# V by halves of its heads, scores and mix between the V matmuls of the second half, and a tiled layout of the transposed rows

## The chip, the cores and the metric

The kernel runs on the 8 cores of one Trainium2 chip, each with its own tokens and with no traffic between them. The metric is the device time in microseconds (us) of the slowest core.

## The reference, cut to what matters

One layer over x of 4 x 2048 tokens of 2048 features: a layer norm, an attention without softmax, and a feed-forward net whose SiLU scales the attention's result. Features of a query or key are the sine and cosine of a random projection of the normalised, rotated head. Note that the sum over heads is inside one token: `kv` adds over the 16 heads of a position, not over positions.

```python
xn = _layernorm(x)
q = xn @ Wq.T + bq            # 16 heads of 128
k = xn @ Wk.T + bk            # 8 heads, each used twice
v = xn @ Wv.T + bv            # 8 heads, each used twice
q, k = rope(q), rope(k)
qp, kp = features(q), features(k)                 # sin | cos of a projection, 128 each
kv = einsum('bhsf,bhsd->bsfd', kp, v)             # over the heads of one token
out = einsum('bhsf,bsfd->bhsd', qp, kv) 
s = out.reshape(b, s, 2048) @ Wo.T + bo
g = silu(fwht(silu(xn @ W1.T) * (xn @ W3.T)) @ W2.T)
x = x + s * g
```

## The kernel before

Each core has 1024 tokens for the attention (XATT) and 1024 for the feed-forward net (XFFN). Its program is five hand-written instruction streams, one for each engine, with semaphores between them; nothing is scheduled by a tool, so the order of each stream is the order of its Python code.

TensorE's stream (`tensor_program`) goes in steps `gs`. Steps 0 to 47 are `project`, one head of K or Q by 512 tokens in 16 matmuls, with `norm2`, `rotate` and `spread` of earlier units between them, and transposes (`fill`) of token rows into XNTA (attention) and XNTF (feed-forward). Steps 48 to 63 are `value(v)`: 16 matmuls of V for 128 tokens (`tt`) and 512 of the 1024 columns (`hf`, that is 4 of the 8 heads). Both halves of a `tt` follow each other: `tt, hf = divmod(v, 2)`.

V has to change its layout, since `mix` contracts over the heads of a token. VectorE adds the bias into one of four tiles VT (`value_add`, L751), SyncE stores it to a tensor in HBM, VD (L248), waits for the landing of both halves of a `tt` (L252), and gathers it back into VS with one DMA for each head, eight for a `tt` (L254). The semaphore `d_vs[tt]` counts these gathers.

When all V matmuls are done, the 32 pairs follow. Pair p is 32 of the 1024 tokens as two groups of 16. `scores(p)` (L456) multiplies K by Q, two matmuls of 256 columns into bank 0, 1, 4 or 5; VectorE multiplies by a mask into one of three tiles AM (L792, the tiles are called QB in rows); `mix(p)` (L471) multiplies V by it into bank 6, 7, 2 or 3, after `d_vs[p // 4]`; ScalarE copies the result into MIXT (L645). MIXT has the same memory as XNTA, and pair p writes within elements 1024 * (p // 2) to 1024 * (p // 2) + 1023 of it. The output projection (L513) starts when all 32 pairs are in MIXT.

GpSimd loads the weights, as a DMA of 1 MB in HBM that lands as 512 KB of bf16, into a ring of eight slots (`load(n)`, L321): n from 0 to 23 is K and Q, 24 to 31 is V, 32 to 47 Wo, then W1 and W3, then W2. A slot is loaded again when its reader is done. For V and Wo this is:

```python
        g.wait_ge(s_pj, NSTEP)
        for n in range(N_WO, N_WO + 8):
            load(n)
```

`s_pj` counts the steps, so all eight first loads of Wo are issued behind the last V matmul. Loads on GpSimd are one DMA queue (q0 in the page), SyncE's stores and gathers another (q1).

Of the kernel before, what the change touches and what calls it, by code (L numbers as in the profile page):

```python
# [11 lines left out]
ALU = mybir.AluOpType  # L12
# [20 lines left out]
ATT_FILL_STEP = {3: 4, 4: 5, 6: 6, 7: 7}  # L33
NPAIR = 32
NWO = 32
NUP = NA * 2
# [5 lines left out]
def unit(u):  # L42

    b, x = divmod(u, 8)
    return b, x, (b // 2) * 8 + x, b % 2


# [12 lines left out]
def build_program():  # L60
# [105 lines left out]
    QB = [sb(f"QB{i}", [128, 512], BF16, actx) for i in range(3)]  # L166
    AM = QB
    SQ = [sb(f"SQ{i}", [128, 512], BF16, actx) for i in range(2)]
    QC = [sb(f"QC{i}", [128, 512], BF16, actx) for i in range(2)]
    QS = [sb(f"QS{i}", [128, 512], BF16, actx) for i in range(2)]  # L170
    PF = [sb(f"PF{i}", [128, 512], F32, actx) for i in range(2)]
    TF = sb("TF", [128, 512], F32, actx)
# [56 lines left out]
    def sync_program(sp):  # L229
# [13 lines left out]
        sp.wait_ge(s_xn, 16)  # L243
        for tt in range(8):
            for hf in range(2):
                v = tt * 2 + hf
                sp.wait_ge(s_va, v + 1)
                sp.dma_start(bass.AP(VD, tt * 128 * 1024 + hf * 512, [[1024, 128], [1, 512]]),  # L248
                             VT[v % 4][:, :]).then_inc(d_v[v % 4], 16)
            for hf in range(2):  # L250
                v = tt * 2 + hf
                sp.wait_ge(d_v[v % 4], 16 * (v // 4 + 1))  # L252
            for j in range(HK):
                sp.dma_start(bass.AP(VS, j * 16 * 64 * 128 + tt * 8 * 128, [[64 * 128, 16], [128, 8], [1, 128]]),  # L254
                             bass.AP(VD, tt * 8 * 16384 + j * 128, [[1024, 16], [16384, 8], [1, 128]])
                             ).then_inc(d_vs[tt], 16)
# [40 lines left out]
    def pool_program(g):  # L297
# [49 lines left out]
        for gs in range(NSTEP):  # L347
            if 1 <= gs <= NUNIT:
                b, x, n, c = unit(gs - 1)
                if c == 1:  # L350
                    g.wait_ge(s_pj, gs)
                    load(n + RING)
            if 16 <= gs < 48 and gs % 4 == 0:
                rstd(8 + (gs - 16) // 4)
            if gs == 50:
                g.wait_ge(s_tr, 32)
                g.dma_start(BOB[:, :], bass.AP(BOD, 0, [[0, 128], [1, DM]])).then_inc(d_bo, 16)
        g.wait_ge(s_pj, NSTEP)
        for n in range(N_WO, N_WO + 8):
            load(n)  # L360
# [12 lines left out]
    def tensor_program(t):  # L373
# [17 lines left out]
        def project(u):  # L391
            b, x, n, c = unit(u)
            if u == 0:
                t.wait_ge(s_tc, 8)
            if u == 8:
                t.wait_ge(s_tc, 16)
            t.wait_ge(*w_landed(n))
            if u >= 2:
                t.wait_ge(s_sq, u - 1)
            for k in range(NK):  # L400
                ins = t.matmul(P[2 + u % 2][:, :], wslot(n, k * 128, 128),  # L401
                               XNTA[:, k * TOK + c * 512:k * TOK + c * 512 + 512],
                               start=(k == 0), stop=(k == NK - 1))
            ins.then_inc(s_pj, 1)

        def value(v):
            tt, hf = divmod(v, 2)
            gs = NUNIT + v
# [4 lines left out]
            for k in range(NK):  # L413
                n = N_V + hf * 4 + k // 4
                if tt == 0 and k % 4 == 0:
                    t.wait_ge(*w_landed(n))
                ins = t.matmul(P[2 + gs % 2][:, :], XNTA[:, k * TOK + tt * 128:k * TOK + tt * 128 + 128],  # L417
                               wslot(n, (k % 4) * 512, 512), start=(k == 0), stop=(k == NK - 1))
            ins.then_inc(s_pj, 1)

# [28 lines left out]

        def scores(p):  # L450
            if p >= 4:
                t.wait_ge(s_am, p - 3)
# [9 lines left out]
        def mix(p):  # L462
            t.wait_ge(s_am, p + 1)
            if p % 4 == 0:
                t.wait_ge(d_vs[p // 4], 16 * HK)
            if p >= 4:
                t.wait_ge(s_me, p - 3)
            bank = P[(6, 7, 2, 3)[p % 4]]
            for j in range(2):
                gr = 2 * p + j  # L470
                ins = t.matmul(bank[:, j * 256:(j + 1) * 256], VS[:, gr * 128:(gr + 1) * 128],  # L471
                               AM[p % 3][:, j * 256:(j + 1) * 256], start=True, stop=True)
# [112 lines left out]
    def scalar_program(a):  # L585
        def copy_fill(tile, half):
            f = tile * 2 + half
            dst, col = (XNTA, tile * 128) if tile < 8 else (XNTF, (tile - 8) * 128)
            bank = PT[f % 2] if f < 16 else PT[0]
            a.wait_ge(s_tr, f + 1)  # L590
            a.copy(free(dst, half * 8 * TOK + col, (TOK, 8), (1, 128), row=NK * TOK),  # L591
                   free(bank, 0, (128, 8), (1, 128), row=1024)).then_inc(s_tc, 1)

# [31 lines left out]
        for tile in range(4):  # L625
            copy_fill(tile, 0)
            copy_fill(tile, 1)
        for gs in range(NUNIT + 13):
            if 0 <= gs - 1 < NUNIT:
# [13 lines left out]
        for p in range(NPAIR):  # L643
            a.wait_ge(s_mx, p + 1)
            a.copy(free(MIXT, p // 2 * 1024 + p % 2 * 32, (16, 2), (64, 16), (1, 16), row=64 * 256),  # L645
                   free(P[(6, 7, 2, 3)[p % 4]], 0, (256, 2), (16, 16), (1, 16), row=512)).then_inc(s_me, 1)

# [26 lines left out]
    def vector_program(v):  # L674
# [69 lines left out]
        def value_add(i):  # L744
            tt, hf = divmod(i, 2)
            if i == 0:
# [13 lines left out]
        v.wait_ge(d_cst32, 32)  # L760
        for gs in range(NSTEP + 1):
            if 3 <= gs < 7:
# [16 lines left out]
            if 0 <= y < NUNIT:  # L779
                remain(y)  # L780
            if u >= NUNIT:
                value_add(u - NUNIT)
            if 16 <= gs < 48 and gs % 4 == 0:
# [4 lines left out]
        for p in range(NPAIR):  # L788
            v.wait_ge(s_sc, p + 1)
            if p >= 3:  # L790
                v.wait_ge(s_mx, p - 2)
            v.tensor_tensor(free(AM[p % 3], 0, (256, 2), (1, 256), row=512),  # L792
                            free(P[(0, 1, 4, 5)[p % 4]], 0, (256, 2), (1, 256), row=512),
                            free(MASK, 0, (0, 2), (1, 256), row=256), op=ALU.mult).then_inc(s_am, 1)

# [192 lines left out]
```

## Time and profile before

| | us |
|---|---|
| median of 3 runs | 1849.05 |
| lowest and highest | 1848.96, 1851.92 |
| the profiled execution | 1850.91 |
| its span, slowest core (core 4) | 1849.4 |
| spans of the eight cores | 1841.4 to 1849.4 |
| mean granted TensorE clock, all cores | 0.989 to 0.992 |

The span reaches from the first to the last instruction of a core; the execution's time is 1.5 us more. All rows are of core 4 and count time from its first instruction. In a row of the timeline, the first number is the start, the second the duration of the merged instructions, and the bracket at the end tells how long the engine was idle and what ended it. Rows of `SPq` are DMA issues of SyncE, and their duration is that of the issue, not of the transfer.

### The profile page before, as it was taken

To read this page: it belongs to the slowest core of one execution; us is meant where nothing else is said; L and a number is where in the kernel's file an instruction comes from. 1 tells how busy PE (TensorE), PEld (TensorE's weight loads), DVE (VectorE), ACT (ScalarE), POOL (GpSimd) and SP (SyncE) were. 2 spreads that over 40 slices of the span, in tenths; PEclk is the share of its full clock that TensorE was granted. 3 is DMA by queue.
4 is the path that set the end of the run, shared out by engine and by line. 5 is a ranking of instruction groups with operands and counts; after the bars stand their busy time and mean duration, and the time that the engine had idled before them with its cause. 6 is when DMAs were issued, how large, how long until landed. Compare 5 with 4: busy or idle time off the path is not lost.

```text
span 1849.4 us, 22740 instructions; the slowest of 8 cores (1841.4 to 1849.4 us)
## 1 busy us (share of the span) xinstructions
PE 1767.0 (96%) x8220; PEld 812.1 (44%) x8384; DVE 705.6 (38%) x1144; ACT 339.8 (18%) x563; POOL 149.8 (8%) x287
## 2 busy tenths in 40 slices
PE   4899999599999999999999999999998999999997
PEld 2444444244444444444444444444443444444443
DVE  4578875312112221423114231241328353453532
ACT  2566751300011111111111111111110010000101
POOL 2201000000000000000000000000000000000000
PEclk9999999799999999999999999999999999999999
DMA  9746363647645544554455444544457567494711
GB/s 222 149 85 137 78 104 76 102 85 126 105 69 80 79 70 69 79 80 70 69 79 81 70 69 78 80 71 68 77 81 141 91 134 139 81 182 80 149 45 57
DMA packets 68796, 175.04 MB, mean 95 GB/s; under 512 B 16720, under 2 KB 27216, under 8 KB 66640
## 3 DMA queue, kind: packets, MB, share of 16 engines
q0 software_dynamic: 36144, 127.42, 44.0%
q1 hardware_dynamic: 32544, 46.17, 8.9%
q8 instruction: 70, 1.15, 0.3%
q14 instruction: 38, 0.31, 0.1%
HBM read 286.28 MB, written 14.68 MB: 163 GB/s over the span
## 4 chain that ended last, share of the span: by engine, by line
PE 89%; DMA 4%; DVE 3%; issue 2%; ACT 1%; SPq 1%; POOL 0%; DVEq 0%; ACTq 0%; POOLq 0%
PE p L541 48%; PE p L553 23%; PE p L401 7%; PE p L513 6%; PE p L417 2%; PE p L525 1%; DMA VD<-VT 1%; DVE NM L738 1%; DMA W<-WKQ 1%; DMA QX<-XATT 1%; PE pt L387 0%; DVE U L820 0%; PE p L447 0%; PE p L428 0%; PE p L436 0%
## 5 line engine op out<-in xcount | busy, mean ns | idle before, releaser
L541 PE MATMUL p<-XNTF,W 128*128 128x512 bf16 x4015 | 899.5, 379 | 4.3
L541 PEld LDWEIGHTS p<-XNTF,W 128*128 128x128 bf16 x4096 | 400.8, 98 | 483.2
L809 DVE TENSOR_TENSOR U<-SIL,p 128x512 bf16<-128x512 bf16 x128 | 88.1, 688 | 679.2 <-PE p L541 656.7
L553 PE MATMUL p<-W2Ta,U 128*128 128x512 bf16 x1506 | 334.7, 380 | 7.9 <-DVE W2Ta L843 6.3
L657 ACT ACTIVATE SIL<-p 128x512 bf16<-128x512 f32 x128 | 76.4, 597 | 886.4 <-PE p L541 868.3
L553 PEld LDWEIGHTS p<-W2Ta,U 128*128 128x128 bf16 x1536 | 150.4, 98 | 189.6 <-issue 10.0
L401 PE MATMUL p<-XNTA,W 128*128 128x512 bf16 x751 | 174.7, 383 | 4.6 <-ACT XNTA L591 2.0
L321 POOL DMA_DIRECT2D W<-W x128 | 67.9, 531 | 839.9 <-PE p L541 746.0
L553 PE MATMUL p<-W2Tb,U 128*128 128x512 bf16 x501 | 114.2, 383 | 3.9 <-DVE W2Tb L843 3.3
L401 PEld LDWEIGHTS p<-XNTA,W 128*128 128x128 bf16 x768 | 74.8, 99 | 92.9 <-issue 8.6
L513 PE MATMUL p<-W,MIXT 128*128 128x512 bf16 x501 | 112.6, 385 | 1.8 <-ACT MIXT L645 1.3
L666 ACT ACTIVATE SIL<-p 128x512 bf16<-128x512 f32 x32 | 19.1, 597 | 439.0 <-PE p L553 424.5
L842 DVE TENSOR_TENSOR W2Ta<-W2P 128x1024 bf16<-128x1024 bf16 x48 | 33.2, 692 | 154.0 <-PE p L553 152.6
L818 DVE TENSOR_TENSOR U<-U 128x1024 bf16<-128x1024 bf16 x128 | 88.1, 688 | 6.1 <-DVE U L820 0.5
L820 DVE TENSOR_TENSOR U<-U 128x1024 bf16<-128x1024 bf16 x128 | 87.6, 685 | 0.0
L553 PEld LDWEIGHTS p<-W2Tb,U 128*128 128x128 bf16 x512 | 50.5, 99 | 65.0 <-issue 5.8
L513 PEld LDWEIGHTS p<-W,MIXT 128*128 128x128 bf16 x512 | 50.7, 99 | 63.6 <-issue 5.1
L651 ACT CAST U<-p 128x512 bf16<-128x512 f32 x128 | 74.2, 580 | 2.7 <-PE p L525 2.5
L321 POOL DMA_DIRECT2D W<-W2Q x64 | 33.9, 530 | 393.2 <-DVE W2P L832 340.5
L417 PE MATMUL p<-W,XNTA 128*128 128x512 bf16 x251 | 56.8, 379 | 1.9 <-DVE VT L751 1.7
L802 DVE TENSOR_TENSOR STG<-p,BOB 128x512 bf16<-128x512 f32 x32 | 22.1, 692 | 94.0 <-PE p L513 94.0
L525 PE MATMUL p<-U,H128s 128*128 128x512 bf16 x125 | 47.2, 379 | 0.8 <-ACT U L651 0.6
(70 smaller groups left out, 885.8 us busy)
## 6 DMA issues: line engine op xcount, KB each, us to landing
W<-W POOLq DMA_DIRECT2D x128, 512.0 KB, 5.8
W<-W2Q POOLq DMA_DIRECT2D x64, 512.0 KB, 6.0
W<-WKQ POOLq DMA_DIRECT2D x24, 512.0 KB, 6.7
XT<-XFFN SPq DMA_DIRECT2D x8, 1024.0 KB, 6.3
W<-WO POOLq DMA_DIRECT2D x16, 512.0 KB, 15.0
XR<-XFFN SPq DMA_DIRECT2D x32, 256.0 KB, 16.5
OUT<-XR SPq DMA_DIRECT2D x32, 256.0 KB, 4.4
XT<-XATT SPq DMA_DIRECT2D x4, 1024.0 KB, 9.1
```

What stands on the lines that cost most here:

```text
L321: g.dma_start(wslot(n, 0, 2048), bass.AP(src, j * 128 * 2048, [[2048, 128], [1, 2048]])).then_inc(d_w[n % RING], 16)
L401: ins = t.matmul(P[2 + u % 2][:, :], wslot(n, k * 128, 128), XNTA[:, k * TOK + c * 512:k * TOK + c * 512 + 512], start=(k == 0), stop=(k = ...
L417: ins = t.matmul(P[2 + gs % 2][:, :], XNTA[:, k * TOK + tt * 128:k * TOK + tt * 128 + 128], wslot(n, (k % 4) * 512, 512), start=(k == 0), ...
L513: ins = t.matmul(P[q % 8][:, :], MIXT[:, m * 1024 + r * 128:m * 1024 + r * 128 + 128], wslot(n, (m % 4) * 512, 512), start=(m == 0), stop= ...
L525: t.matmul(P[6 + w % 2][:, :], H128[:, :], U[:, a * TOK + tc * 512:a * TOK + tc * 512 + 512], start=True, stop=True).then_inc(s_h, 1)
L541: ins = t.matmul(P[bank + z][:, :], wslot(n, k * 128, 128), XNTF[:, k * TOK + tc * 512:k * TOK + tc * 512 + 512], start=(k == 0), stop=(k ...
L553: ins = t.matmul(P[tt][:, :], U[:, PHYS[a] * TOK + tt * 128:PHYS[a] * TOK + tt * 128 + 128], w2t(i, hi * 512, 512), start=(i % 16 == 0 and ...
L651: a.copy(U[:, i * TOK + tc * 512:i * TOK + tc * 512 + 512], P[6 + w % 2][:, :]).then_inc(s_he, 1)
L657: a.activation(SIL[w % 2][:, :], P[2 * (w % 3)][:, :], AF.Silu).then_inc(s_silu, 1)
L809: v.tensor_tensor(U[:, i * TOK + tc * 512:i * TOK + tc * 512 + 512], SIL[w % 2][:, :], P[2 * (w % 3) + 1][:, :], op=ALU.mult).then_inc(s_g ...
L818: v.tensor_tensor(U[:, spare * TOK:(spare + 1) * TOK], U[:, pi * TOK:(pi + 1) * TOK], U[:, pj * TOK:(pj + 1) * TOK], op=ALU.add).then_inc( ...
L820: v.tensor_tensor(U[:, pj * TOK:(pj + 1) * TOK], U[:, pi * TOK:(pi + 1) * TOK], U[:, pj * TOK:(pj + 1) * TOK], op=ALU.subtract).then_inc(s ...
```

## The change

It has four parts.

- V comes by halves of its heads: `hf, tt = divmod(v, 8)`, so steps 48 to 55 make heads 0 to 3 of all tokens and 56 to 63 heads 4 to 7. Each value has its own store and four gathers, which SyncE issues behind the store of the next value.
- Scores, masks, mixes and copies of four pairs go into each step from 58 on (scores) and 59 on (mixes), after each fourth V matmul. Three steps without V matmuls (64 to 66, `NTAIL`) take what is left. AM has six tiles, the mixes alternate between banks 6 and 7.
- XNTA is laid out by tiles of 128 tokens (2048 elements each) in place of by blocks of features; the pairs of tile `tt` in MIXT then lie where XNTA's tile `tt` was. The projections read four runs of 128 elements.
- GpSimd issues the first four loads of Wo (n = 32 to 35) at step 56, when V's first half has left their slots, and the next four after step 63.

```diff
+PAIR_STEP = 58
+NTAIL = NV // 2 - (NUNIT + NV - PAIR_STEP) + 1
...
+def pairs_at(gs):
+
+    first = 4 * (gs - PAIR_STEP)
+    return range(first, first + 4) if 0 <= first < NPAIR else ()
...
-    AM = QB
...
+    AM = QB + SQ + QC[:1]
...
-        for tt in range(8):
-            for hf in range(2):
-                v = tt * 2 + hf
+        for v in range(NV + 1):
+            if v < NV:
+                hf, tt = divmod(v, 8)
                 sp.wait_ge(s_va, v + 1)
                 sp.dma_start(bass.AP(VD, tt * 128 * 1024 + hf * 512, [[1024, 128], [1, 512]]),
                              VT[v % 4][:, :]).then_inc(d_v[v % 4], 16)
-            for hf in range(2):
-                v = tt * 2 + hf
-                sp.wait_ge(d_v[v % 4], 16 * (v // 4 + 1))
-            for j in range(HK):
+            if v == 0:
+                continue
+            hf, tt = divmod(v - 1, 8)
+            sp.wait_ge(d_v[(v - 1) % 4], 16 * ((v - 1) // 4 + 1))
+            for j in range(hf * 4, hf * 4 + 4):
...
+            if gs == 56:
+                g.wait_ge(s_pj, gs)
+                for n in range(N_WO, N_WO + 4):
+                    load(n)
...
         g.wait_ge(s_pj, NSTEP)
-        for n in range(N_WO, N_WO + 8):
+        for n in range(N_WO + 4, N_WO + 8):
             load(n)
...
-                               XNTA[:, k * TOK + c * 512:k * TOK + c * 512 + 512],
+                               free(XNTA, c * 4 * DM + k * 128, (DM, 4), (1, 128), row=NK * TOK),
...
-        def value(v):
-            tt, hf = divmod(v, 2)
+        def value(v, beside):
+            hf, tt = divmod(v, 8)
...
+                if k % 4 == 3:
+                    beside(k // 4)
...
         def scores(p):
+            if p == 0:
+                t.wait_ge(s_tc, 32)
+                t.wait_ge(s_p, NUNIT)
+                t.wait_ge(s_nm, 6)
+            if p % 16 == 0:
+                t.wait_ge(s_sin, NUNIT - 8 if p == 0 else NUNIT)
...
-            if p >= 4:
-                t.wait_ge(s_me, p - 3)
-            bank = P[(6, 7, 2, 3)[p % 4]]
+            if p < 2:
+                t.wait_ge(s_ue, NUNIT)
+            else:
+                t.wait_ge(s_me, p - 1)
+            bank = P[6 + p % 2]
...
-        for gs in range(NSTEP):
+        for gs in range(NSTEP + NTAIL):
+            def pair_work(i):
+                for p in pairs_at(gs - 1)[i:i + 1]:
+                    mix(p)
+                for p in pairs_at(gs)[i:i + 1]:
+                    scores(p)
+
             if gs < NUNIT:
                 project(gs)
+            elif gs < NSTEP:
+                value(gs - NUNIT, pair_work)
             else:
-                value(gs - NUNIT)
+                for i in range(4):
+                    pair_work(i)
...
-        t.wait_ge(s_sin, NUNIT)
         t.wait_ge(s_va, NV)
-        for p in range(NPAIR + 2):
-            if p < NPAIR:
-                scores(p)
-            if p >= 2:
-                mix(p - 2)
-
```

ScalarE's copy of pair p (`mix_out`, the line that was L645) stands in its step `gs` for the pairs of `gs - 1`, VectorE's `mask` for the pairs of `gs` behind that step's `value_add`.

Three places show the order. First TensorE, from the last `spread` (step 57) on. Before, where the row of 96 is steps 58 to 63, and QB, VS are a mix:

```order
L447 MATMUL p<-HL,SELs 128x512
L417 MATMUL p<-W,XNTA 128x512 x96
L456 MATMUL p<-QK 128x256 x6
L471 MATMUL p<-QB,VS 128x256 x2
L456 MATMUL p<-QK 128x256 x2
L471 MATMUL p<-QB,VS 128x256 x2
```

and with the change, from the end of step 58 into step 59:

```order
L430 MATMUL p<-W,XNTA 128x512 x4
L478 MATMUL p<-QK 128x256 x2
L430 MATMUL p<-W,XNTA 128x512 [waits s_va]
L430 MATMUL p<-W,XNTA 128x512 x3
L495 MATMUL p<-QB,VS 128x256 [waits s_am,d_vs0,s_ue]
L495 MATMUL p<-QB,VS 128x256
L478 MATMUL p<-QK 128x256 [waits s_am]
L478 MATMUL p<-QK 128x256
L430 MATMUL p<-W,XNTA 128x512 x4
```

The first mix, with its wait for the gathers of tile 0, now has V matmuls behind it in the queue.

Second, SyncE's stores (VD<-VT) and gathers (VS<-VD). Before:

```order
L248 DMA VD<-VT 128x512 [waits s_va] x2
L254 DMA VS<-VD 16x8x128 [waits d_v2,d_v3]
L254 DMA VS<-VD 16x8x128 x7
L248 DMA VD<-VT 128x512 [waits s_va] x2
L254 DMA VS<-VD 16x8x128 [waits d_v0,d_v1]
```

and with the change, where each gather group waits for the store ahead of the one just issued:

```order
L256 DMA VD<-VT 128x512 [waits s_va]
L263 DMA VS<-VD 16x8x128 [waits d_v3]
L263 DMA VS<-VD 16x8x128 x3
L256 DMA VD<-VT 128x512 [waits s_va]
L263 DMA VS<-VD 16x8x128 [waits d_v0]
L263 DMA VS<-VD 16x8x128 x3
```

Four gathers have moved behind each store, in place of eight behind two.

Third, GpSimd's loads behind those of V. Before:

```order
L329 TENSOR_TENSOR RS<-RS,PHASEs 128x1 [waits s_ve]
L321 DMA W<-WV 128x2048 [waits s_pj] x4
L357 DMA BOB<-BO 128x2048 [waits s_tr]
L321 DMA W<-WO 128x2048 [waits s_pj]
L321 DMA W<-WO 128x2048 x7
```

and with the change:

```order
L338 TENSOR_TENSOR RS<-RS,PHASEs 128x1 [waits s_ve]
L330 DMA W<-WV 128x2048 [waits s_pj] x4
L370 DMA BOB<-BO 128x2048 [waits s_tr]
L330 DMA W<-WO 128x2048 [waits s_pj]
L330 DMA W<-WO 128x2048 x3
L330 DMA W<-WO 128x2048 [waits s_pj]
L330 DMA W<-WO 128x2048 x3
```

The eight loads have become two groups of four, the first with a wait for 56 steps in place of 64.

## Rows read from the trace of the kernel before

**Rows 1.** The page: the span, and TensorE's busy time.

```profile
span 1849.4 us, 22740 instructions; the slowest of 8 cores (1841.4 to 1849.4 us)
...
PE 1767.0 (96%) x8220; PEld 812.1 (44%) x8384; DVE 705.6 (38%) x1144; ACT 339.8 (18%) x563; POOL 149.8 (8%) x287
```

**Rows 2.** The chain of waits in order of time: start us, us, what.

```profile
322.31 22.06 DMA VD<-VT
...
348.82 5.57 DMA VS<-VD
```

**Rows 3.** Timeline of TensorE: V matmuls of step 55, and of steps 58 to 63.

```profile
287.39 3.62 PE L417 MATMUL p<-W,XNTA 128*128 128x512 bf16 x15
...
298.40 20.88 PE L417 MATMUL p<-W,XNTA 128*128 128x512 bf16 x94
```

**Rows 4.** The same timeline: scores (QK), mixes (QB,VS), first matmuls of the projection (W,MIXT).

```profile
337.84 0.38 PE L471 MATMUL p<-QB,VS 128*128 128x256 bf16 x2
338.06 0.38 PE L456 MATMUL p<-QK 128*128 128x256 bf16 x2
...
339.34 0.38 PE L456 MATMUL p<-QK 128*128 128x256 bf16 x2
354.63 0.58 PE L471 MATMUL p<-QB,VS 128*128 128x256 bf16 x2 [14.91 <-DMA VS<-VD]
...
358.65 6.67 PE L513 MATMUL p<-W,MIXT 128*128 128x512 bf16 x18 [1.31 <-ACT MIXT L645]
```

**Rows 5.** Timeline of the DMA issues, of SyncE and of GpSimd.

```profile
303.33 3.63 SPq L254 DMA_DIRECT2D VS<-VD  x8
...
319.83 4.23 POOL L321 DMA_DIRECT2D W<-WO  x8 [56.33 <-PE p L417]
```

**Rows 6.** DMA issues of windows: 256.9:257.3, 297:312, 320.2:320.3, 321.6:321.8, 323.1:323.4, 323.55:323.9; us to landing.

```profile
W<-WV POOLq DMA_DIRECT2D x1, 512.0 KB, 6.7
...
VS<-VD SPq DMA_DIRECT2D x20, 32.0 KB, 2.1
VD<-VT SPq DMA_DIRECT2D x4, 128.0 KB, 1.9
...
W<-WO POOLq DMA_DIRECT2D x1, 512.0 KB, 8.3
VS<-VD SPq DMA_DIRECT2D x1, 32.0 KB, 8.3
...
W<-WO POOLq DMA_DIRECT2D x1, 512.0 KB, 19.3
VD<-VT SPq DMA_DIRECT2D x1, 128.0 KB, 19.3
...
W<-WO POOLq DMA_DIRECT2D x1, 512.0 KB, 27.4
...
W<-WO POOLq DMA_DIRECT2D x1, 512.0 KB, 29.6
```

**Rows 7.** Timeline of VectorE: bias additions of values 6 and 7, the last phase.

```profile
289.80 0.68 DVE L751 TENSOR_TENSOR VT<-p,BVB 128x512 bf16<-128x512 f32 x1
...
293.46 0.68 DVE L751 TENSOR_TENSOR VT<-p,BVB 128x512 bf16<-128x512 f32 x1
...
298.74 0.69 DVE L702 TENSOR_TENSOR PF<-QK,p 128x512 f32<-128x512 bf16 x1 [0.92 <-PE p L447]
```

**Rows 8.** Groups by form: ScalarE's copies, mixes, scores; busy us and mean ns of one.

```profile
L645 ACT CAST MIXT<-p 128x512 bf16<-128x512 f32 x32 | 17.9, 587 | 38.4 <-PE p L471 37.7
...
L471 PE MATMUL p<-QB,VS 128*128 128x256 bf16 x64 | 12.8, 287 | 18.0 <-DMA VS<-VD 14.9 <-DVE QB L792 1.8 <-ACT MIXT L645 0.5
L456 PE MATMUL p<-QK 128*128 128x256 bf16 x64 | 12.1, 276 | 1.0 <-DVE VT L751 1.0
```

**Rows 9.** Sums over windows: us, busy of each engine, granted TensorE clock, DMA share, GB/s.

```profile
358.00:364.00 6.00, 5.35 (x13) 2.10 (x15) 0.00 (x0) 0.02 (x1) 0.00 (x0) 0.50 0.00 0
364.00:370.00 6.00, 6.00 (x29) 2.74 (x28) 1.38 (x2) 0.00 (x0) 0.00 (x0) 1.00 0.10 33
```

More of the change, by code:

```diff
@@ L416, in value @@
                     t.wait_ge(*w_landed(n))
-                ins = t.matmul(P[2 + gs % 2][:, :], XNTA[:, k * TOK + tt * 128:k * TOK + tt * 128 + 128],
+                ins = t.matmul(P[2 + gs % 2][:, :], XNTA[:, tt * DM + k * 128:tt * DM + k * 128 + 128],
                                wslot(n, (k % 4) * 512, 512), start=(k == 0), stop=(k == NK - 1))
-            ins.then_inc(s_pj, 1)
+                if k == NK - 1:
+                    ins.then_inc(s_pj, 1)
+                if k % 4 == 3:
+                    beside(k // 4)
         def norm2(u):
@@ L471, in mix @@
                 ins = t.matmul(bank[:, j * 256:(j + 1) * 256], VS[:, gr * 128:(gr + 1) * 128],
-                               AM[p % 3][:, j * 256:(j + 1) * 256], start=True, stop=True)
+                               AM[p % 6][:, j * 256:(j + 1) * 256], start=True, stop=True)
             ins.then_inc(s_mx, 1)
@@ L587, in copy_fill @@
             f = tile * 2 + half
-            dst, col = (XNTA, tile * 128) if tile < 8 else (XNTF, (tile - 8) * 128)
             bank = PT[f % 2] if f < 16 else PT[0]
             a.wait_ge(s_tr, f + 1)
-            a.copy(free(dst, half * 8 * TOK + col, (TOK, 8), (1, 128), row=NK * TOK),
-                   free(bank, 0, (128, 8), (1, 128), row=1024)).then_inc(s_tc, 1)
+            if tile < 8:
+                dst = free(XNTA, tile * DM + half * TOK, (128, 8), (1, 128), row=NK * TOK)
+            else:
+                dst = free(XNTF, half * 8 * TOK + (tile - 8) * 128, (TOK, 8), (1, 128), row=NK * TOK)
+            a.copy(dst, free(bank, 0, (128, 8), (1, 128), row=1024)).then_inc(s_tc, 1)
         def take(u):
@@ L627, in scalar_program, with mix_out @@
             copy_fill(tile, 1)
-        for gs in range(NUNIT + 13):
+        def mix_out(p):
+            a.wait_ge(s_mx, p + 1)
+            a.copy(free(MIXT, p // 2 * 1024 + p % 2 * 32, (16, 2), (64, 16), (1, 16), row=64 * 256),
+                   free(P[6 + p % 2], 0, (256, 2), (16, 16), (1, 16), row=512)).then_inc(s_me, 1)
+        for gs in range(NSTEP + NTAIL):
             if 0 <= gs - 1 < NUNIT:
@@ L641, in scalar_program @@
                 copy_fill(8 + (gs - 20) // 4, (gs - 20) % 4)
[L643 to L646, printed above, removed]
+            for p in pairs_at(gs - 1):
+                mix_out(p)
         def evict(w):
@@ L744, in value_add @@
         def value_add(i):
-            tt, hf = divmod(i, 2)
+            hf, tt = divmod(i, 8)
             if i == 0:
@@ L760, in vector_program, with mask @@
         v.wait_ge(d_cst32, 32)
-        for gs in range(NSTEP + 1):
+        def mask(p):
+            if p == 0:
+                v.wait_ge(s_u, NUNIT)
+            v.wait_ge(s_sc, p + 1)
+            if p >= 6:
+                v.wait_ge(s_mx, p - 5)
+            v.tensor_tensor(free(AM[p % 6], 0, (256, 2), (1, 256), row=512),
+                            free(P[(0, 1, 4, 5)[p % 4]], 0, (256, 2), (1, 256), row=512),
+                            free(MASK, 0, (0, 2), (1, 256), row=256), op=ALU.mult).then_inc(s_am, 1)
+        for gs in range(NSTEP + NTAIL):
             if 3 <= gs < 7:
@@ L780, in vector_program @@
                 remain(y)
-            if u >= NUNIT:
+            if NUNIT <= u < NSTEP:
                 value_add(u - NUNIT)
+            for p in pairs_at(gs):
+                mask(p)
             if 16 <= gs < 48 and gs % 4 == 0:
@@ L786, in vector_program @@
                 normalise(8 + (gs - 18) // 4)
[L788 to L794, printed above, removed]
         v.wait_ge(d_bo, 16)
```

## The prediction

> **What bounds the kernel now.** I read the page first: the span, then TensorE's busy share. It is near full nearly everywhere [rows 1], so there is little to gain outside the few places where it stands idle. The largest is the one which the change aims at. In the chain of waits, in order of time, the stretch from 322 to 354 us is no engine's work: it is one store of V and, behind it, the gathers that read V back [rows 2]. The timeline of TensorE shows the same stretch from its side. The V matmuls end at 298.40 + 20.88 = 319.28 us [rows 3]. The 32 pairs of scores and mix then start, and TensorE stops after 339.34 + 0.38 us; it stands 14.91 us until a gather (VS<-VD) has landed, and the output projection starts at 358.65 us [rows 4]. So from the last V matmul to the projection it takes 358.65 - 319.28 = **39.4 us**. The matmuls of one kind in one pair are 0.22 us apart [rows 4], so scores and mix together need 32 x 0.44 = 14 us of that.
>
> Why is the gather late? GpSimd issues eight loads of Wo from 319.83 us, about 0.52 us apart [rows 5]. The DMA issues taken one at a time [rows 6] show what SyncE's small transfers then get. The first load lands 8.3 us after its issue, and the gather whose issue is under way at the same time (window 320.2 to 320.3) 8.3 us after its own. The fourth load takes 19.3, and the store issued beside it (321.6 to 321.8) also 19.3; the next store, behind the fifth load, takes 22.1 [rows 2]. In the quiet stretch from 297 to 312 us the same gathers take 2.1 us and the same stores 1.9 [rows 6]. I read this as **one small transfer passed for each load**, whatever its size, in the order of SyncE's queue. The fourth load lands 19.3 + 3 x 0.52 = 20.8 us after the first was issued. Small transfers that are left when the loads are through follow quickly: the eighth load lands at 323.47 + 29.6 = 353.1 us, the last of eight gathers at 348.82 + 5.57 = 354.4 [rows 2, 6].
> The Trainium skill (DMA: Bandwidth & Descriptors, section on queues, rings and completion order) says that each DMA engine goes round-robin between queues and drains a whole packet of descriptors before it switches. By that rule a second queue does not get past the loads for free, which is the sum below; if SyncE's transfers kept their quiet 2 us, the sum would be that of the second rival.
>
> **The parts of the change**, against the profiled execution.
>
> 1. *Pairs among the V matmuls.* Of 32 pairs, 24 scores and 20 mixes move between the matmuls of steps 58 to 63, at 0.22 us each: 44 x 0.216 = 9.5 us. The last 0.4 us of it lies behind the last V matmul. The first scores also wait for VectorE's last phase (298.74 + 0.69 = 299.43 [rows 7], against 298.40 + 0.86 when TensorE is there): 0.2 us. So the last V matmul ends **9.3 us later**, if nothing stalls. VectorE's masks (the shape of its additions, 0.68 us each [rows 7], so 2.7 us in a step of 5.2) and ScalarE's copies (0.59 [rows 8]) are covered by the four V matmuls between pairs.
>
> 2. *The layout.* A projection's moving operand now comes in four runs of 128 elements. Scores read runs of 16 today and take 276 ns for 256 columns, the mixes with one run 287 [rows 8]. Cost 0. Its bounds: nothing below (no work goes), and 768 matmuls by at most 5 ns of difference, 4 us, above; I take 0 since the row with the shorter runs is no slower. The copies into XNTA move the same 1024 elements on ScalarE.
>
> 3. *Stores and gathers.* Still 16 stores and 64 gathers, but a gather of value v is now queued behind the store of value v+1. In quiet this is just in time: VectorE's addition ends 2.0 us behind the last V matmul of a step, a store and four gathers are five issues of 0.45 [rows 5], and the last takes 2.1 to land [rows 6]: 6.4 us, where TensorE is at the mix 0.43 + 5.17 + 0.86 = 6.5 us on. So 0 to 1 us in all; I take 0.
>
> 4. *Four loads of Wo at step 56: the first hold.* s_pj reaches 56 at 291.01 us [rows 3]; GpSimd issues 0.55 us behind (as 319.28 to 319.83), so at 291.56. SyncE has just stored value 6 (addition over at 289.80 + 0.68 = 290.48 [rows 7]) and issues its gathers from 290.94 on, 0.45 us apart. The last two fall behind the first load. In queue behind them: the store of value 7 (294.2: 293.46 + 0.68 [rows 7]), four gathers of value 6, the store of value 8 (a step of 3.67 us later, 297.9). Two gathers, a store and a gather pass with the four loads, the last at 291.56 + 20.8 = 312.4. Three gathers and store 8 follow within 1.3 us: 313.7. Only then does SyncE, which stands at that store, issue the gathers of value 8: 1.4 us to the last issue, 2.1 to land, **317.2**. The first mix needs them, and TensorE is at it at 298.6 + 20 x 0.216 + 0.86 = 303.8. It stands **13.5 us** there, in the middle of step 59, with the rest of the V matmuls behind it. If the loads begin as fast as one alone (6.7 us in place of 8.3 [rows 6]), all is 1.6 us sooner and the stall 11.9.
>
> 5. *The clock.* Behind the idle stretch of today the granted clock is 0.50 (the lower of TensorE's two levels, 1.2 for 2.4 GHz) from 358 to 364, while the projection has been dense since 358.65; from 364 it is 1.00 [rows 9]. Those 5.3 us cost half of themselves, 2.6 us. The projection keeps this cost, since it again starts behind an idle stretch. The new stall adds **2.6 us** more (bounds 0 and 4.7, half of the whole 9.4 us from 354.63 to 364).
>
> 6. *The tail: the second hold.* Counted from the new end of the V matmuls, E: the other four loads are issued from E + 0.55, the store of value 15 at about E + 2.1, then the four gathers of value 14. The store passes with the first load, three gathers with the others, the fourth gather behind them: E + 0.55 + 20.8 + 0.4 = E + 21.8, and mix 24 waits for that. From there today's end took 358.65 - 354.63 = 4.0 us with four mixes; now it is eight, four of them with scores, 0.86 us each at the low clock: 4.0 + 3.4. The projection starts at E + **29.2** where it was 39.4. The loads 36 to 39 themselves are needed 27 us later and cost nothing.
>
> **Sum**: 9.3 + 13.5 + 2.6 + 29.2 - 39.4 = **+15 us**. With the quicker start of part 4 in both holds it is 15.2 - 3.2 = +12.0. I take +14.5, nearer to the first, since small transfers stand beside the loads in both holds, as in the rows. The stages behind are the same instructions with the same waits. The profiled execution took 1850.91 us, so it would take 1865.4; the median of the runs shown is 1.86 lower: **1863.5 us**.
>
> **Rivals.**
> *Loads in short queues are faster.* Of the eight, the last came 29.6 + 0.52 - 27.4 = 2.7 us behind the one ahead, and a load alone takes 6.7 us [rows 6]. Four would then be through 6.7 + 3 x 2.7 = 14.8 us behind the first issue, each hold is 6.0 us shorter, and the sum is 15.2 - 12.0 = +3.2: 1852.3 us. Against it: the first four of today were slower than that, with the same small transfers beside them. In the Trainium skill (same page, anatomy of one DMA) the fit is 2.0 us and 436 GB/s; four loads of 1 MB read would by that be through after 11.6 us and the time about 1843. The rows have eight loads in 33 us [rows 5, 6], so I leave no chance of its own beyond this rival's.
> *The small transfers pass freely* (the side of faster). If what held them today was eight loads deep in one queue and four are not enough, or SyncE's come ahead, each keeps 2 us. Then there is no first stall, value 14's gathers land at E + 6.5 and the projection starts at E + 12.4 at the full clock: 9.3 + 12.4 - 39.4 - 2.6 = -20 us, 1829 us. It decides if a gather issued beside four loads lands within some 5 us. Against it: the gather behind the very first load took 8.3 us [rows 6].
> *The first hold misses the mix, the second stays.* If store 8 slipped ahead, parts 4 and 5 fall: 9.3 + 29.2 - 39.4 = -0.9, 1848 us. Against it: seven small transfers stand in the queue before it.
> *Worse.* If each small transfer cost more than one load's share, or the two holds move other cores apart, 1871 us and more.
>
> **How the numbers follow.** Forecast (1857 to 1870) 0.72; faster loads (1849 to 1857) 0.10; first hold missed (1846 to 1849) 0.05; free passage (1829) 0.08; worse 0.05. The range 1847 to 1870 leaves out free passage, worse and a part of the 1848 case, about 0.15. A measurement tells about 0.2% from no change, 3.7 us: faster 0.10, same 0.06, slower 0.84.
>
> **What would show it.** In the timeline of TensorE, one stall of 11 to 14 us behind the first four V matmuls of step 59, near 304 us, put down to VS<-VD; near it a clock of 0.50; then V matmuls to about 344; 20 mixes and 24 scores among them; a second stall near 348 of about 18 us, and the projection's first matmul at about 373. Store 8 takes over 14 us to land. It is wrong if the stall at 304 us is under 5 us, if store and gathers beside the four loads land within 5 us, or if the last V matmul ends before 335.

## The result, and the profile after the change

The changed kernel took **1858.27 us** (median of 6 runs), the kernel before 1849.4 beside it. The ratio is **1.0041, 95% interval 1.0025 to 1.0057**: 7.6 us slower. The medians count all runs, the ratio only those in which no core ran in the chip's slower state (here the four from 1855.89 to 1858.81), so it is not the quotient of the two medians. A second measurement of the same code gave 1.005 (1.0036 to 1.0063). The forecast was 1863.5, slower; the range 1847 to 1870 holds the result, but the predicted loss of 14.5 us was nearly twice too large.

The profiled execution took 1856.71 us. Its page:

```profile
span 1855.2 us, 22749 instructions; the slowest of 8 cores (1843.1 to 1855.2 us)
...
PE 1769.5 (95%) x8222; PEld 815.1 (44%) x8384; DVE 707.2 (38%) x1144; ACT 340.4 (18%) x563; POOL 150.1 (8%) x287
```

Beside [rows 1], TensorE's busy time is 2.5 us more and the span 5.8 us longer; the remaining 3.3 us are idle time. Core 6 is the slowest here, core 4 was before; so what follows is read core by core, or as a mean of the eight. The timeline of TensorE on core 6, pieces at the two holds:

```profile
305.25 1.03 PE L430 MATMUL p<-W,XNTA 128*128 128x512 bf16 x4
316.31 0.58 PE L495 MATMUL p<-QB,VS 128*128 128x256 bf16 x2 [10.03 <-DMA VS<-VD]
316.69 0.63 PE L478 MATMUL p<-QK 128*128 128x256 bf16 x2
317.11 1.91 PE L430 MATMUL p<-W,XNTA 128*128 128x512 bf16 x4
...
342.51 0.81 PE L430 MATMUL p<-W,XNTA 128*128 128x512 bf16 x3
...
346.59 0.38 PE L495 MATMUL p<-QB,VS 128*128 128x256 bf16 x2 [2.83 <-DMA VS<-VD]
...
361.41 0.58 PE L495 MATMUL p<-QB,VS 128*128 128x256 bf16 x2 [11.95 <-DMA VS<-VD]
...
367.93 2.61 PE L539 MATMUL p<-W,MIXT 128*128 128x512 bf16 x6 [0.93 <-ACT MIXT L658]
```

Where the kernel before has one stall of 14.91 us [rows 4], there are now two, each at a mix and each put down to VS<-VD: 10.03 us in the middle of the V matmuls, and 2.83 + 11.95 behind them. The last V matmul ends at 342.51 + 0.81 = 343.3, and the projection starts 24.6 us later, where it was 39.4. The chain of waits of that core shows that both stalls have the shape that the prediction gave them, a store with the gathers of its value behind it, and then a gather alone:

```profile
299.89 12.84 DMA VD<-VT
312.79 0.30 SPq L263
...
314.09 1.98 DMA VS<-VD
...
348.66 12.51 DMA VS<-VD
361.17 0.24 issue
```

The DMA issues in narrow windows, in order (293.6:293.7, 295.4:295.6, 299.95:300.1, 314.2:314.4, 345.6:345.7, 348.8:349.0; the last column is us to landing):

```profile
W<-WO POOLq DMA_DIRECT2D x1, 512.0 KB, 7.9
VS<-VD SPq DMA_DIRECT2D x1, 32.0 KB, 3.8
...
W<-WO POOLq DMA_DIRECT2D x1, 512.0 KB, 16.3
...
VD<-VT SPq DMA_DIRECT2D x1, 128.0 KB, 12.8
...
VS<-VD SPq DMA_DIRECT2D x1, 32.0 KB, 2.0
...
W<-WO POOLq DMA_DIRECT2D x1, 512.0 KB, 15.1
VD<-VT SPq DMA_DIRECT2D x1, 128.0 KB, 10.5
...
VS<-VD SPq DMA_DIRECT2D x1, 32.0 KB, 12.5
```

The store issued at 299.89 landed at 312.73, 1 us behind the fourth load (issued at 295.3, 16.3 us: 311.6), and on all eight cores it landed 0.9 to 1.7 us behind that load. The gather issued near 314.2, when the loads were through, took its quiet 2.0 us. The count of the prediction, one small transfer for each load, does not hold: 4 to 7 of SyncE's transfers issued beside the loads landed by the time of the fourth, more than half of them behind the third. Nothing about a gather has changed, only what stands beside it.

The clock, by sums over windows of core 6 (behind the five busy times of PE, PEld, DVE, ACT and POOL stand the granted clock, as a share of full speed, then DMA share and GB/s):

```profile
306.00:316.00 10.00, 0.27 (x2) 0.00 (x0) 0.81 (x2) 0.00 (x0) 0.00 (x0) 0.72 0.70 161
316.00:322.00 6.00, 5.70 (x23) 2.95 (x24) 1.55 (x3) 1.64 (x3) 0.00 (x0) 0.61 0.10 22
322.00:340.00 18.00, 17.89 (x111) 10.89 (x112) 11.89 (x18) 8.00 (x15) 0.00 (x0) 1.00 0.16 45
```

Behind the stall TensorE runs at a mean granted clock of 0.61 for 6 us, which costs about 0.39 x 6 = 2.3 us. From 322 on it is at 1.00 and 99% busy, pairs and V matmuls together.

One table for all kernels, worked out from their traces as means over the eight cores, in us. V: from the first V matmul to the end of the last. Tail: from there to the first projection matmul. WO: the projection. V + tail is what the change is about.

| kernel | V | tail | V + tail | WO |
|---|---|---|---|---|
| before | 62.6 | 38.1 | 100.7 | 112.8 |
| the change | 84.3 | 24.0 | 108.3 | 111.1 |
| all loads late (e1) | 74.3 | 37.0 | 111.3 | 112.3 |
| last loads wait (e2) | 83.8 | 12.9 | 96.7 | 111.2 |
| first loads tiny (e3) | 74.2 | 12.3 | 86.5 | 111.9 |
| before, loads wait (e4) | 62.8 | 22.6 | 85.4 | 112.4 |
| pairs from 61 (e6) | 69.0 | 15.9 | 84.9 | 110.6 |
| pairs from 60 (e6b) | 73.5 | 13.5 | 87.0 | 110.8 |
| loads in quarters (e7) | 87.0 | 23.5 | 110.5 | 112.4 |
| pairs from 64 (e8) | 63.5 | 22.0 | 85.5 | 111.0 |

The change: V + 21.7, tail - 14.1, WO - 1.7, together +5.9 us.

### The profile page after: what moved, and what is told of

The parts are those of the page before. It is cut to its first block, busy times and chain, and to the rows that moved or that the text cites. A ratio compares the mean times of both kernels' runs of the same rounds, so it can differ in the third digit from the quotient of the medians.

```text
span 1855.2 us, 22749 instructions; the slowest of 8 cores (1843.1 to 1855.2 us)
## 1 busy us (share of the span) xinstructions
PE 1769.5 (95%) x8222; PEld 815.1 (44%) x8384; DVE 707.2 (38%) x1144; ACT 340.4 (18%) x563; POOL 150.1 (8%) x287
## 4 chain that ended last, share of the span: by engine, by line
PE 89%; DMA 4%; DVE 3%; issue 2%; ACT 1%; POOL 0%; SPq 0%; DVEq 0%; ACTq 0%; POOLq 0%
PE p L567 47%; PE p L579 23%; PE p L414 6%; PE p L539 6%; PE p L430 2%; PE p L551 1%; DMA W<-WKQ 1%; DVE NM L768 1%; DMA VS<-VD 1%; DMA VD<-VT 1%; DMA QX<-XATT 1%; PE p L451 0%; DVE U L854 0%; PE p L463 0%; DMA XT<-XATT 0%
## 5 line engine op out<-in xcount | busy, mean ns | idle before, releaser
L539 PEld LDWEIGHTS p<-W,MIXT 128*128 128x128 bf16 x512 | 50.5, 99 | 62.6 <-issue 3.5
L681 ACT CAST U<-p 128x512 bf16<-128x512 f32 x128 | 74.2, 580 | 2.7 <-PE p L551 2.5
L430 PE MATMUL p<-W,XNTA 128*128 128x512 bf16 x248 | 62.7, 393 | 2.1 <-DVE VT L781 1.7
L627 ACT ACTIVATE QB<-p,BKQs 128x512 bf16<-128x512 f32 x48 | 33.0, 688 | 81.6 <-PE p L414 81.6
## 6 DMA issues: line engine op xcount, KB each, us to landing
W<-WO POOLq DMA_DIRECT2D x16, 512.0 KB, 11.6
```

Of the source, the lines that this page charges most:

```text
L430: ins = t.matmul(P[2 + gs % 2][:, :], XNTA[:, tt * DM + k * 128:tt * DM + k * 128 + 128], wslot(n, (k % 4) * 512, 512), start=(k == 0), st ...
L539: ins = t.matmul(P[q % 8][:, :], MIXT[:, m * 1024 + r * 128:m * 1024 + r * 128 + 128], wslot(n, (m % 4) * 512, 512), start=(m == 0), stop= ...
L681: a.copy(U[:, i * TOK + tc * 512:i * TOK + tc * 512 + 512], P[6 + w % 2][:, :]).then_inc(s_he, 1)
```

## The experiments

The theory: each of the two groups of Wo loads holds SyncE's stores and gathers until it is through, so TensorE pays twice, and the pairs among the V matmuls are worth little against it. The rivals: the V matmuls became dearer by the layout; the pairs themselves cost the time; the hold comes of the depth of one load rather than of the loads' number.

### Undo the early group: all eight loads behind step 63

```diff
-            if gs == 56:
-                g.wait_ge(s_pj, gs)
-                for n in range(N_WO, N_WO + 4):
-                    load(n)
...
-        for n in range(N_WO + 4, N_WO + 8):
+        for n in range(N_WO, N_WO + 8):
```

> The changed kernel, with all eight first loads of Wo behind step 63, as in the kernel before. Theory (one of SyncE's transfers passes for each load): the stall in step 59 is gone (under 1 us, from 10.0), and so is its low clock (2.2 us). The end becomes the long one again: store 15 and the four gathers of value 14 pass with the first five loads, the gathers of value 15 with the last three and behind them, so mix 28 comes some 31 us behind the last V matmul and the projection 35 us behind it (24.6 now). Sum against the changed kernel: -12 + 11 = -1, about 1856 us. Rival (the pairs among the V matmuls cost the time by themselves: ports, banks, clock): the stall in step 59 stays, and the end grows on top, 1865 us or more.

Measured: 1859.83 us, ratio 1.0061 (1.0047 to 1.0074). The timeline of TensorE on its core 4:

```profile
304.45 0.38 PE L491 MATMUL p<-QB,VS 128*128 128x256 bf16 x2 [1.43 <-DMA VS<-VD]
...
332.71 0.38 PE L491 MATMUL p<-QB,VS 128*128 128x256 bf16 x2 [2.96 <-DMA VS<-VD]
...
358.85 0.58 PE L491 MATMUL p<-QB,VS 128*128 128x256 bf16 x2 [23.85 <-DMA VS<-VD]
...
364.05 0.38 PE L491 MATMUL p<-SQ,VS 128*128 128x256 bf16 x2 [1.89 <-DMA VS<-VD]
```

The stall in the V matmuls is 1.43 us in place of some 10, so **the four early loads make the first stall**: V falls by 10.0 us against the change. But the tail grows by 13.0 us, where 11 were expected: mixes of the last two tiles need the store and the gathers that stand behind all eight loads, a single stall of 23.85 us. The pairs that filled the old tail's wait have moved away from it. So splitting the loads was not the mistake by itself: undone alone, the kernel is no faster. V here, 74.3, is 11.7 above before: 9.3 for the pairs, the stall of 1.4, and 1 us not told apart.

### Hold the last four loads back until the last gather has landed

```diff
+        g.wait_ge(d_vs[7], 16 * HK)
         for n in range(N_WO + 4, N_WO + 8):
```

> The changed kernel, but GpSimd issues the last four loads (36 to 39) only when the gathers of tile 7 have landed (one more wait, on d_vs[7]). Theory: the second hold goes. Stores and gathers at the end keep 2 us each, the projection starts about 12.5 us behind the last V matmul in place of 24.6, and the low clock at its start goes too: -12 to -14 us, about 1844 us. The first stall stays at 10 us. The loads are needed 27 us into the projection and are not waited for. Rival (the late start of the projection is the pace of VectorE and ScalarE with the pairs): 24 us stays, 1857.

Measured: 1843.82 us, ratio 0.998 (0.9971 to 0.999). Timeline of TensorE, core 5:

```profile
342.12 0.38 PE L496 MATMUL p<-QB,VS 128*128 128x256 bf16 x2 [1.37 <-DMA VS<-VD]
...
348.11 0.58 PE L496 MATMUL p<-QB,VS 128*128 128x256 bf16 x2 [3.71 <-DMA VS<-VD]
...
354.59 30.77 PE L540 MATMUL p<-W,MIXT 128*128 128x512 bf16 x134 [0.93 <-ACT MIXT L659]
```

The tail is 12.9 us, 11.1 less than in the change; V stays at 83.8. **The second hold is the last four loads**, and one wait on GpSimd removes it. The projection does not wait for W later: there the four loads are issued from 349.7 and the fourth lands 14.8 us behind the first issue, long before its tile is needed.

### Take the first hold away too: the early loads cut to 8 columns

This kernel leaves out nearly all of the first four tiles of Wo. It keeps the wait of the one above.

```diff
                 for n in range(N_WO, N_WO + 4):
-                    load(n)
+                    g.dma_start(wslot(n, 0, 8), bass.AP(WO, (n - N_WO) * 128 * 2048, [[2048, 128], [1, 8]])
+                                ).then_inc(d_w[n % RING], 16)
```

> As e2_last_loads_wait, and the four loads at step 56 are cut to 8 of their 2048 columns (same number of transfers, almost no bytes). It leaves out nearly all of the first four weight tiles of the output projection. Theory: the first hold needs the loads' bytes; with a four-hundredth of them the stall in step 59 falls from 10 us to under 2, and the time to about 1832. This is the price of the intended schedule with no transfer in its way. Rival (it is the number of transfers in the queue, or SyncE's own chain of store and gather that is too long for one step): the stall stays over 5 us and the time over 1838.

Measured: 1832.37 us, ratio 0.992 (0.9907 to 0.9932). Timeline of TensorE, core 1:

```profile
305.25 0.38 PE L497 MATMUL p<-QB,VS 128*128 128x256 bf16 x2 [1.52 <-DMA VS<-VD]
...
336.68 0.38 PE L497 MATMUL p<-QB,VS 128*128 128x256 bf16 x2 [2.43 <-DMA VS<-VD]
...
342.88 42.33 PE L541 MATMUL p<-W,MIXT 128*128 128x512 bf16 x182 [0.93 <-ACT MIXT L660]
```

V falls by 9.6 us to 74.2: the loads' bytes, not their issue, make the first stall. Its tail of 12.3 us is what the prediction's rival of free passage said (12.4). With both holds gone the structure of the change takes 86.5 us for V and tail, 21.8 less than the change itself. Two waits for gathers remain on this core even then: 1.5 us among the V matmuls, where the prediction's part 3 said 0 to 1 us, and 2.4 us in the tail, where the rival's price already had one.

### The same wait in the kernel before

```diff
+        g.wait_ge(d_vs[7], 16 * HK)
         for n in range(N_WO, N_WO + 8):
```

> The kernel before with one more wait: GpSimd issues the eight first loads of Wo when the gathers of tile 7 have landed. Nothing of the change is in it. Theory: the 22 us store and the 15 us stall go; gathers land about 8.5 us behind the last V matmul, the pairs are done at about 21.7 (their pace is VectorE's, 0.61 us each), the fourth load lands at about 26, so the projection starts near 22 and waits 1 to 2 us for weights: -15 us and -2 us for the clock, about 1833 us. Rival (loads of Wo issued late are missed by the projection as much as the gathers miss them now): the projection starts or stalls until 35 us behind the last V matmul, 1845 to 1849 us.

Measured: 1834.82 us, ratio 0.9927 (0.9914 to 0.9939). Timeline of TensorE, core 1:

```profile
297.44 20.88 PE L418 MATMUL p<-W,XNTA 128*128 128x512 bf16 x96
...
340.84 1.89 PE L514 MATMUL p<-W,MIXT 128*128 128x512 bf16 x8 [0.93 <-ACT MIXT L646]
343.21 1.02 PE L514 MATMUL p<-W,MIXT 128*128 128x512 bf16 x4 [0.48 <-DMA W<-WO]
346.69 38.58 PE L514 MATMUL p<-W,MIXT 128*128 128x512 bf16 x178 [2.46 <-DMA W<-WO]
```

The stall of 14.91 us [rows 4] is gone, and the projection waits only 0.48 + 2.46 us for its weights. **One line gives 0.73%, 13.5 us**, without moving a pair. V + tail is 85.4 us, less than the 86.5 of the kernel with the pairs among the V matmuls and tiny loads.

### The layout alone

Before, with the rows laid out tile by tile and nothing else of the change.

```diff
-                               XNTA[:, k * TOK + c * 512:k * TOK + c * 512 + 512],
+                               free(XNTA, c * 4 * DM + k * 128, (DM, 4), (1, 128), row=NK * TOK),
...
-                ins = t.matmul(P[2 + gs % 2][:, :], XNTA[:, k * TOK + tt * 128:k * TOK + tt * 128 + 128],
+                ins = t.matmul(P[2 + gs % 2][:, :], XNTA[:, tt * DM + k * 128:tt * DM + k * 128 + 128],
```

> The kernel before with the tiled layout of XNTA alone (ScalarE's copies, the projections' moving operand in four runs of 128, V's stationary operand). Theory: costs nothing, 1847 us on this chip as the kernel before, within 0.2%, and the projections' matmuls keep their 379 ns. Rival (strided reads slow the projections): up to 4 us more, with the mean of the projections' matmuls at 384 ns or over.

Measured: 1848.07 us, ratio 0.9994 (0.9972 to 1.0016), no difference that the measurement can tell. Groups by form, of this kernel, for the projections that now read four runs of 128:

```profile
L401 PE MATMUL p<-XNTA,W 128*128 128x512 bf16 x768 | 177.2, 385 | 4.4 <-ACT XNTA L594 3.5 <-DMA W<-WKQ 0.9
```

and of the kernel before, where they read one run of 512:

```profile
L401 PE MATMUL p<-XNTA,W 128*128 128x512 bf16 x751 | 174.7, 383 | 4.6 <-ACT XNTA L591 2.0 <-DMA W<-WKQ 1.6
```

The mean of one is 385 ns on the slowest core, beside 383. The rival had named 384 ns or over as its sign, and 385 is over it. But the sign was set too near: before had 383 on its slowest core, not the 379 of the expectation, and over the eight cores the means are 382.9 and 382.6 ns. The interval of the time reaches to 3.0 us more, under the rival's 4. So the cost of the layout is nothing that can be told here, and the rival of a dearer layout falls.

### Where the pairs stand: from step 61, 60 or 64 in place of 58

All three keep the wait of the second experiment. With a later first step, fewer pairs stand among the V matmuls and the first mix comes later, near the time at which the early loads are through; from 64 on none is among them.

```diff
-PAIR_STEP = 58
+PAIR_STEP = 61
...
+        g.wait_ge(d_vs[7], 16 * HK)
         for n in range(N_WO + 4, N_WO + 8):
```

> The changed kernel with the wait of e2_last_loads_wait and the first scores at step 61 in place of 58, so mixes start at step 62. Theory: the first hold still ends about 58 us behind the first V matmul, but TensorE is at the first mix only then, so it stalls under 1 us and keeps its clock. 12 scores and 8 mixes lie among the V matmuls; the other 20 and 24 go at VectorE's pace of 0.61 us behind them. The projection starts about 84 us behind the first V matmul (100.7 before, 108.3 with the change), 1831 us, and so beats e4_before_loads_wait by about 4 us. Rival (the stall moves with the mixes, as it is SyncE's chain that is late): still over 5 us of stall, 1838 us or more.

> As e6_pairs_from_61 with the first scores at step 60. Theory: TensorE is at the first mix 3.6 us before the hold ends and stalls that long; four scores and four mixes more are hidden among the V matmuls, which gives back under 2 us. About 1833 us, 2 us over e6_pairs_from_61. Rival (hiding pairs is worth more than a short stall costs): faster than e6_pairs_from_61.

> As e6_pairs_from_61 with the first scores at step 64: no pair lies among the V matmuls any more; V by halves, the four early loads and the wait of the last four for the gathers stay. Theory: once no transfer is in the way, the place of the pairs hardly matters, since behind the V matmuls they go at VectorE's 0.61 us, among them they cost TensorE 0.43 each: the V stretch takes 62.8 us, the way to the projection 21.5, together 84.3 (84.9 in e6_pairs_from_61). So 1829 to 1832 us. Rival (hiding pairs among V matmuls is what gains): as 12 scores and 8 mixes of e6 are no longer hidden, 4 to 6 us more, 1835 us.

Measured: from 61, **1829.84 us, ratio 0.9892 (0.9855 to 0.9928)**; from 60, 1832.75, 0.9906 (0.9872 to 0.9939); from 64, 1831.54, 0.9917 (0.9905 to 0.993). Timeline of TensorE, pairs from 61, core 2:

```profile
308.56 1.04 PE L431 MATMUL p<-W,XNTA 128*128 128x512 bf16 x4 [2.26 <-DVE VT L782]
...
309.82 1.91 PE L431 MATMUL p<-W,XNTA 128*128 128x512 bf16 x4
...
315.42 0.38 PE L496 MATMUL p<-QB,VS 128*128 128x256 bf16 x2
...
340.53 9.66 PE L540 MATMUL p<-W,MIXT 128*128 128x512 bf16 x44 [0.93 <-ACT MIXT L659]
```

No mix waits for a gather on this core; on five others the first waits 1.0 to 2.6 us. The first hold still reaches TensorE by another way: VectorE's bias addition waits 7.46 us there for the store that frees its tile VT, and the V matmuls behind it 2.26 us. From 61 beats the kernel before by 1.1% and, by the ratio of the two ratios, the change by 1.5%. Its ratio is the lowest measured. But the interval of that ratio overlaps with those of 60, of 64, and of the kernel before with the wait alone (0.9914 to 0.9939), and V + tail is 84.9 us with twelve scores among the V matmuls, 87.0 with those of step 60 too and 85.5 with none. So once the loads stand aside, **it is worth 2 us at most where the pairs are**: TensorE has to issue them anyway. The tail with all pairs in it takes 22.0 us against the 14 us that they need of TensorE. VectorE's masks set the pace there. With pairs from 64, on core 2:

```profile
323.51 1.88 DVE L798 TENSOR_TENSOR QB<-p,MASKs 128x512 bf16<-128x512 f32 x3
325.31 1.28 DVE L798 TENSOR_TENSOR SQ<-p,MASKs 128x512 bf16<-128x512 f32 x2
```

Three masks start within 325.31 - 323.51 = 1.80 us, one each 0.60 us, so 32 take 19 us; the other 3 us are the wait for the first mask and the last mix and copy. The difference of 8 us is the most that moving pairs can gain, and the waits of 1 to 5 us behind the first hold take most of it back.

### Does a hold come of the load's size? Each of the eight loads in four parts

```diff
-            g.dma_start(wslot(n, 0, 2048), bass.AP(src, j * 128 * 2048, [[2048, 128], [1, 2048]])
-                        ).then_inc(d_w[n % RING], 16)
+            m = 4 if N_WO <= n < N_WO + 8 else 1
+            for i in range(m):
+                c = 2048 // m
+                g.dma_start(wslot(n, i * c, c), bass.AP(src, j * 128 * 2048 + i * c, [[2048, 128], [1, c]])
+                            ).then_inc(d_w[n % RING], 16)
```

> The changed kernel with each of the eight first loads of Wo cut into four transfers of a quarter of its columns: the same bytes, loads at the same two places. Theory (one of SyncE's transfers passes for each transfer of GpSimd): four times as many of them pass in the same time. Store 8 lands about 6 us after its issue in place of 13, the stall in step 59 falls from 10 to 5 or 6 us, and at the end the projection starts about 17 us behind the last V matmul in place of 24. Sum -11 us and some of the low clock, 1845 us. Rival (SyncE's transfers wait for the bytes ahead of them, as in one queue in order of issue): both stalls stay as they are, 1857 us.

Measured: 1857.23 us, ratio 1.0043 (1.0021 to 1.0065), the time of the change. The DMA issues of its core 1, windows 290.1:290.4, 292.7:293, 297.3:297.5:

```profile
W<-WO POOLq DMA_DIRECT2D x1, 128.0 KB, 5.1
...
W<-WO POOLq DMA_DIRECT2D x2, 128.0 KB, 8.1
VD<-VT SPq DMA_DIRECT2D x1, 128.0 KB, 9.3
...
W<-WO POOLq DMA_DIRECT2D x1, 128.0 KB, 13.2
VD<-VT SPq DMA_DIRECT2D x1, 128.0 KB, 13.2
```

Small transfers still land near the part beside which they were issued, most of them within 2 us, but they pass about one to two parts each (eight of them issued from 290.5 to 297.4, beside thirteen parts). By the last landing of the first four loads 15 to 17 of SyncE's transfers are through, where the change had 4 to 7. That did not help: the same four loads took 25.1 us from first issue (290.17) to last landing (315.31) instead of 18.0 on the same core of the change (23.5 instead of 17.1 as the mean of the eight), store 8 took 12.5 us (11.9 in the change, both as means), and SyncE's own issues beside them stretched from 0.45 us to 0.82, 0.97 and 1.54. The stall is 13.34 us on that core, 11.32 in the change. So "one small transfer for each load, whatever its size" is no rule, and cutting the loads is no remedy.
The Trainium skill (DMA: Bandwidth & Descriptors, section on queues, rings and completion order) has each DMA engine change queue at packets, not at whole transfers. That small transfers get through between the parts and ahead of the last load agrees with it; no run here shows packets one by one, nor where the time of the smaller parts went.

### The change once more, beside the pairs from 64

> The changed kernel itself once more, on the chip that also runs e8_pairs_from_64, for a ratio against the kernel before on the same chip: 1.0041 with an interval of 1.0025 to 1.0057 the first time. Both theories: 1.003 to 1.006, the V stretch 84 us and the way from it to the projection 24 us, as the mean of the cores.

Measured, on the same chip as the pairs from 64: 1855.45 us, ratio 1.005 (1.0036 to 1.0063), against their 0.9917. Two edits separate the two (the step, and the wait), 23.9 us. V is 84.2 us here and the tail 24.7, as means of the cores.

## Why the prediction came out as it did

The direction and the two holds were right, the size was off by nearly half, and some steps of the sum missed.

*Part 1, pairs among the V matmuls, 9.3 us.* Right to some 1 us: with the first hold gone, V is 11.6 us longer, and 1.5 of that is a wait for a gather.

*Part 2, the layout, 0.* Right, by the layout alone.

*Part 3, stores and gathers, 0 to 1 us, taken as 0.* Too small, and by a misread row. The prediction lets VectorE's addition end 2.0 us behind the last V matmul of its step. Its own rows have 3.1: step 55 ends at 287.39 + 3.62 = 291.01 and the addition of its value at 293.46 + 0.68 = 294.14 [rows 3, 7]. With the first loads tiny, the last gather of value 8 lands 7.0 to 7.2 us behind the end of step 57, and the mix is due at 5.9; it waits 1.3 to 1.5 us. The margin of 0.1 us was never there.

*Part 4, the first hold, a stall of 13.5 us.* The right place and cause (the experiments that take the loads away take the stall away), mis-sized: 7.5 to 11.3 us on the eight cores, mean 9.2. The step that failed is **the 20.8 us until the fourth load has landed**. It was read from core 4 of before, the slowest core; over its eight cores the same quantity is 15.5 to 22.3, mean 19.3, and in the kernel with the layout alone, whose loads stand in the same place, 17.9. In the change the first group takes 17.1 on average and the last 15.9. Less the 3.7 us between 20.8 and 17.1, the forecast of the stall is 9.8. I had chosen the row with small transfers beside it, and left the rival of faster loads (14.8 us) 0.10. Four loads with nothing beside them do take 14.7 us (mean of eight cores, last loads waiting), so the truth lies between forecast and rival. Store 8, forecast at over 14 us, took 12.8 on core 6 and 10.3 to 13.4 on the eight. That more small transfers passed than one for each load did no harm, since the sum asks only when the fourth load lands: store 8 was forecast 1.3 us behind it and came 1.1 us behind it.

*Part 5, the clock, 2.6 us.* Right: 2.3 on core 6. Behind the first stall the granted clock was 0.50 for 3.3 to 6.0 us on the eight cores, which costs 2.1 in the mean.

*Part 6, the tail, 29.2 us.* It took 24.0 (24.6 on core 6). The fourth gather landed at 361.2, which is E + 17.9 where the prediction has E + 21.8: again the load time. And one cost was charged twice, which the prediction put as "the projection keeps this cost": it had eight pairs at the low clock, and the projection's first 5.3 us at the low clock as well. On core 5 of the change, sums over windows of the pairs behind the stall and of the projection's start:

```profile
362.00:367.00 5.00, 4.73 (x22) 2.52 (x21) 2.76 (x4) 3.48 (x6) 0.00 (x0) 0.50 0.00 0
368.00:374.00 6.00, 5.58 (x26) 2.57 (x27) 0.69 (x1) 0.17 (x1) 0.00 (x0) 1.00 0.05 16
```

The pairs run through the low stretch, and the projection starts at 1.00, where before it was at 0.50 for 5.3 us [rows 9]. Counted from the end of the stall, the clock stayed low for 3.7 to 5.5 us on the cores of the change, and for 7.1 to 9.3 before; the projection starts 6.5 us behind the stall or later. It is so on six of eight cores; on cores 1 and 6 the clock drops again for 3.4 us at 368. On the six the projection takes 110.7 us and on the two 112.4, against 112.8 before, which makes up the 1.7 us by which it is shorter in the mean.

*The sum by its own steps:* V predicted +25.4, took +21.7; tail predicted -10.2, took -14.1; projection predicted 0, took -1.7. So +15.2 became +5.9 in the traces (7.6 by the runs). Near the whole difference is load time in parts 4 and 6 and the clock charged twice.

*The rivals.* Free passage did not occur, but its price was right where a kernel let the small transfers through: tail 12.3 us for 12.4, time 1832.4 for 1829. The first hold did not miss the mix. Faster loads came half true. Within that rival, the figure of about 1843 for loads that are through after 11.6 us does not follow from the prediction's sum: 15.2 - 2 x 9.2 = -3.2, so 1846.

*Open:* whether the first four loads of the change land sooner at all than the first four of eight. The traces with the loads behind V, in groups of eight, have 19.3 (before), 18.4 (all loads late) and 17.9 (the layout alone); the change has 17.1 and, once more, 17.6. Executions differ as much as the kernels do, so most of the error may be no more than one reading on one core. Open too: why the last group is quicker (15.9 and 16.5), and why quarters move the same bytes slower.

## What to carry to other kernels

Before moving work to hide a wait, ask what the wait is for: here small latency-bound transfers stood beside bulk loads that nobody needed yet, and one wait ahead of the loads gave 13 us. With that wait in place, V and tail take 85.4 us where no work was moved and 84.9 to 87.0 us where it was (pairs from 61, 64 and 60). A burst of prefetches brought forward into a dense stage takes its hold with it, so place it where no chain of small transfers is under way, or hold it back until the last one has landed. Read a duration that carries two terms of a sum from all cores, and from more than one execution, not from the slowest core of one.

## What was not expected of the hardware

Cutting loads of 512 KB into four let more small transfers through, but none of them sooner where it counted: the same bytes took 25.1 us in place of 18.0, and SyncE's issues of its own transfers beside them took up to 1.54 us in place of 0.45. A stall of some 2 us is followed by a lower clock in one place and not in another. With the pairs from 61, core 2 stalls 2.26 us, and its granted clock is 0.50 from 309.4 for 3.4 us: a group of four V matmuls that takes 1.03 us elsewhere took 1.91 there. Core 1 stalls longer at the same place and keeps a clock of 1.00:

```profile
310.61 1.02 PE L431 MATMUL p<-W,XNTA 128*128 128x512 bf16 x4 [2.55 <-DVE VT L782]
```

Cores 3 and 7 stall 2.27 and 2.56 us at a mix and keep it as well.

The clock came back sooner behind the stall of the tail in the change (3.7 to 5.5 us) than behind the one of before (7.1 to 9.3), though both stalls are of 11 to 16 us; why stays open, since no run changed that alone.
